# Last layer of a four-layer network: the channel mixing moved into the recurrence's function, products in PSUM, sums on GpSimd

**Profile.** One profiled execution on the slowest core, in us unless ns is written; L12 is line 12 of the kernel. 1 busy time (PEld: TensorE's weight loads), 2 busy tenths in 40 slices (PEclk: granted clock), 3 DMA queues, 4 the chain that ended last, 5 costly groups with the idle time before them and its releaser, 6 DMA issues. The chain is left out here.

```text
span 2721.5 us, 49199 instructions
## 1 busy us (share of the span) xinstructions
PE 2361.2 (87%) x16668; PEld 1392.6 (51%) x16668; DVE 1720.8 (63%) x4914; ACT 1321.8 (49%) x2678; POOL 881.4 (32%) x1044
## 2 busy tenths in 40 slices
PE   4589998998999999999999397899999995888965
PEld 2356766995666676666666265322222223233322
DVE  7646663222566666665666745678878854699994
ACT  2146664443666666665666433156666673321213
POOL 1036664442556733332333213011111110133340
PEclk9679998997999999999999678699999997989978
DMA  5211113103011100000000016111111100000001
GB/s 153 101 52 32 31 31 85 32 25 123 17 31 17 31 2 17 2 17 3 2 2 2 3 44 193 52 32 32 32 33 35 42 6 32 0 0 0 0 0 31
DMA packets 77830, 93.67 MB, mean 34 GB/s; under 512 B 10065, under 2 KB 56162, under 8 KB 75922
## 3 DMA queue, kind: packets, MB, share of 16 engines
q1 hardware_dynamic: 64098, 77.23, 9.4%
q0 software_dynamic: 13488, 13.28, 2.4%
HBM read 54.55 MB, written 35.53 MB: 33 GB/s over the span
## 5 line engine op out<-in xcount | busy, mean ns | idle before, releaser
L957 ACT ACTIVATE WA<-a_E 128x1024 f32<-128x1024 f32 (+3 forms) x384 | 301.3, 815 | 162.1 <-PE a_E L896 123.6
L613 ACT COPY a1b_PT<-a1b_T 128x512 f32<-128x512 f32 (+3 forms) x288 | 153.7, 534 | 206.8 <-PE a1b_T L524 206.8
L434 POOL TENSOR_SCALAR XR<-XR,a1b_rinv 128x384 f32<-128x384 f32 (+1 forms) x192 | 162.0, 856 | 268.3 <-DVE a1b_rinv L686 268.1
L514 PE MATMUL a1b_S<-a1b_Kf,a1b_Qf 64*128 64x512 f32 (+3 forms) x1164 | 243.0, 522 | 0.0
L539 PE MATMUL a1b_O<-a1b_PT,WA 128*64 128x128 f32 x3456 | 225.8, 277 | 14.8 <-ACT WA L617 14.8
L681 DVE COPY a1b_PT<-a1b_T 128x128 f32<-128x128 f32 (+3 forms) x288 | 140.5, 488 | 154.0 <-PE a1b_T L524 153.9
L872 PE MATMUL a_S<-a_KS,a_QS 54*128 54x512 bf16 (+3 forms) x768 | 205.3, 355 | 32.7 <-DVE a_mx L993 19.3
L539 PEld LDWEIGHTS a1b_O<-a1b_PT,WA 128*64 128x64 f32 x3456 | 186.0, 137 | 81.8 <-ACT a1b_PT L613 39.7
L434 POOL TENSOR_SCALAR WA<-WA,a1b_rinv 128x128 f32<-128x128 f32 (+1 forms) x194 | 121.5, 639 | 214.5 <-DVE a1b_rinv L686 214.5
L872 PEld LDWEIGHTS a_S<-a_KS,a_QS 54*128 54x128 bf16 x768 | 60.4, 94 | 236.9 <-DVE a_mx L993 132.0
L604 ACT ACTIVATE XR<-XR,a1b_nmax 128x384 f32<-128x384 f32 (+1 forms) x192 | 168.1, 881 | 3.1
(11 more groups left out here) (402 smaller groups left out, 5135.2 us busy)
## 6 DMA issues: line engine op xcount, KB each, us to landing
WA<-in_w SPq DMA_DIRECT2D x8, 1024.0 KB, 9.4
a_QS<-qstack SPq DMA_DIRECT2D x32, 216.0 KB
a_KS<-kstack SPq DMA_DIRECT2D x32, 216.0 KB
a1b_tb<-tab SPq DMA_DIRECT2D x12, 512.0 KB, 4.6
qstack<-f_parts SPq DMA_DIRECT2D x24, 256.0 KB, 4.0
kstack<-f_parts SPq DMA_DIRECT2D x24, 256.0 KB, 4.2
f_slots<-f1r_zrows SPq DMA_DIRECT2D x9, 516.0 KB, 6.5
f1t_xs<-f_slots SPq DMA_DIRECT2D x9, 516.0 KB, 6.0
```

Of the source, the lines that this page charges most:

```text
L434: pool.tensor_scalar(soft(i0, u), soft(i0, u), rinv[:, n:n + 1], 1.0, ALU.mult, ALU.mult).then_inc(n_sb, 1)
L514: pe.matmul(pS[k % NB][:, 0:hi - lo], Qf[half, b0 % 2, i0 * P:(i0 + 1) * P], Kf[half, b0 % 2, lo:hi], start=True, stop=True).then_inc(s_ps, 1)
L613: act.copy(PT[:, i % 2 * HG + u, lo:hi], pT[0][:, 0:hi - lo]).then_inc(t_sb_a, 1)
L957: act.activation(PT[:, q % NP, :, off:CH], pE[q % 2][:, :, off:CH], ACT.Exp).then_inc(e_sb, 1)
```

**Starting point.**

| what | us |
|---|---|
| time of the profiled execution, and its span in the trace | 2723.18, 2721.5 |
| busy over the whole span: PE, DVE, ACT, POOL | 2361.2, 1720.8, 1321.8, 881.4 |
| last layer norm done, first work of `wkv` | 2301.6 |
| first product of the recurrence (L2174) | 2343.39 |
| first product of sequences 1, 2 and 3 | 2420.23, 2502.64, 2584.82 |
| last backward scan done | 2652.62 |
| last addition into X by `wkv` done | 2677.68 |
| first and last work of `channel_mix` on VectorE | 2678.66, 2711.20 |
| issue of the store | 2712.0 |
| mean of a POOL sum (L1943), of a POOL product (L1945) | 2.189, 2.665 |

**Computes.**

```python
def _L3_attn_ref(x, ...):                      # B, T, D, H, K = 4, 1024, 128, 16, 8
    xc = depthwise_conv3(x)
    dx = xc - x
    t5 = jnp.tanh((x + dx * maa_x) @ maa_w1).reshape(B, T, 5, 32)
    m = jnp.einsum('btfc,fcd->fbtd', t5, maa_w2)
    xw, xk, xv, xr, xg = (x + dx * (maa_i + m[i]) for each i)
    r, k, v, g = xr @ Wr, xk @ Wk, xv @ Wv, jax.nn.silu(xg @ Wg)
    w_log = -jnp.exp(time_decay + jnp.tanh(xw @ decay_w1) @ decay_w2)
    # forward:  S = exp(w_log)[..., None] * S + k[..., None] * v[..., None, :];  y_f = r . S
    # backward: y_b = r . S;  S = exp(w_log)[..., None] * (S + k[..., None] * v[..., None, :])
    y = (y_f + y_b) * jax.nn.sigmoid(dx @ gate_w + gate_b)
    yn = groupnorm(y, groups of 8) * ln_w + ln_b
    return yn * g @ Wo

def _L3_ffn_ref(x, W_r, W_k, W_v, mu_r, mu_k):  # the channel mixing
    x_prev = x shifted by one token
    xr = mu_r * x + (1.0 - mu_r) * x_prev
    xk = mu_k * x + (1.0 - mu_k) * x_prev
    r = jax.nn.sigmoid(xr @ W_r.T)
    return r * (jnp.square(jax.nn.relu(xk @ W_k.T)) @ W_v.T)

xn = _layernorm(x)
x = x + _L3_attn_ref(xn, ...) + _L3_ffn_ref(xn, ...)
```

**Change tried.** The product of key and value is written back into the PSUM tile of the values instead of an SBUF tile, so a scan reads one PSUM and one SBUF operand, and TensorE may write the tile again only after both scans. The sum of the scans is made on GpSimd in every step. The eight chunks of the channel mixing become work inside `wkv`: five of them stand between the preparation steps of the first sequence, ahead of the first scan, and three behind the last scan, between the closing steps of the last sequence; `channel_mix` is not called for this layer any more. The chunks use the recurrence's PSUM tiles and SBUF tiles while it does not.

```diff
--- before.py
+++ after.py
-def wkv(nc, G, tag, w, spare):
+def wkv(nc, G, tag, w, mixer, spare):
...
-    kv, Sf, Ss, Sr = (tile(n, True) for n in ("kv", "Sf", "Ss", "Sr"))
+    Sf, Sr = (tile(n, True) for n in ("Sf", "Sr"))
+    Ss = tile("Ss")
...
-    pV = [ph.ps(f"V{i}", (P, T)) for i in range(2)]
+    pV = kv = [ph.ps(f"V{i}", (P, T)) for i in range(2)]
     pY = ph.ps("Y", (P, T))
     pC = [ph.ps(f"C{i}") for i in range(2)]
+    mw_r, mw_k, mw_v, mu_r, mu_k = mixer
+    EARLY = 5
+    SLOT = (0, 1, 2, 0, 1, 0, 1, 2)
+    LAST_IN = (None, None, None, 0, 1, 3, 4, 2)
+    mdx, mxr, mxk = (ph.sb(n, [P, 3, CH]) for n in ("mdx", "mxr", "mxk"))
+    mkr = [Sf[0][:, 0:CH], Sf[0][:, CH:T], Sf[1][:, 0:CH]]
+    mdelta = [Sr[0][:, 0:CH], Sr[0][:, CH:T], Sr[1][:, 0:CH]]
+    msig = [Sf[1][:, CH:T], Sr[1][:, CH:T], Ss[:, 0:CH]]
+    low = [t[:, 0:CH] for t in (*pV, pY)]
+    high = [t[:, CH:T] for t in (*pV, pY)]
+    l_dx, l_mixed, l_rk, l_relu, l_k2, l_sig, l_v, l_delta, l_tr, l_x = (
+        ph.sem(n) for n in ("ldx", "lmixed", "lrk", "lrelu", "lk2", "lsig", "lv", "ldelta", "ltr", "lx"))
     consts, ca_sb, x5_sb, dec_sb, xv_sb, rs_sb, g1_sb, g2_sb, gn_sb, yg_sb = (
         ph.sem(n) for n in ("consts", "casb", "x5sb", "decsb", "xvsb", "rssb", "g1sb", "g2sb", "gnsb", "ygsb"))
...
-    v_ps, kv_sb, scanned, sum_d, sum_p, sr_sb, y_ps, c_ps = (
-        ph.sem(n) for n in ("vps", "kvsb", "scanned", "sumd", "sump", "srsb", "yps", "cps"))
+    v_ps, kv_ps, scanned, sum_sb, sr_sb, y_ps, c_ps = (
+        ph.sem(n) for n in ("vps", "kvps", "scanned", "sumsb", "srsb", "yps", "cps"))
...
+
+    def tokens(c, by):
+        return XNT[:, c // 2, by + c % 2 * CH:by + (c % 2 + 1) * CH]
...
                         pool.wait_ge(emptied["r"], 2 * b + 2)
                     if n >= 2:
                         pool.wait_ge(y_ps, n - 1)
-                    if s:
-                        pool.wait_ge(sum_d, n // 2 + 1)
-                    else:
-                        pool.wait_ge(scanned, n + 1)
-                        pool.tensor_tensor(Ss[s][:, :], Sf[s][:, :], Sb[:, s, 1:T + 1], ALU.add).then_inc(sum_p, 1)
-                        pool.wait_ge(sum_p, n // 2 + 1)
-                    pool.tensor_tensor(Sr[s][:, :], Ss[s][:, :], r[b % 2][:, :], ALU.mult).then_inc(sr_sb, 1)
+                    pool.wait_ge(scanned, n + 1)
+                    if n:
+                        pool.wait_ge(sr_sb, n)
+                    pool.tensor_tensor(Ss[:, :], Sf[s][:, :], Sb[:, s, 1:T + 1], ALU.add).then_inc(sum_sb, 1)
+                    pool.wait_ge(sum_sb, n + 1)
+                    pool.tensor_tensor(Sr[s][:, :], Ss[:, :], r[b % 2][:, :], ALU.mult).then_inc(sr_sb, 1)
 
...
                 if n >= 2:
-                    pe.wait_ge(kv_sb, n - 1)
+                    pe.wait_ge(scanned, n - 1)
+                else:
+                    pe.wait_ge(l_x, EARLY - 1 + n)
                 for cut in cuts:
                     ins = pe.matmul(pV[n % 2][:, cut], w["Wv8"][:, v * P:(v + 1) * P], xv[b % 2][:, cut], start=True, stop=True)
                 ins.then_inc(v_ps, 1)
...
                 pe.wait_ge(sr_sb, n + 1)
-                if v == 0 and b:
-                    pe.wait_ge(yg_sb, b)
+                if v == 0:
+                    if b:
+                        pe.wait_ge(yg_sb, b)
+                    else:
+                        pe.wait_ge(l_x, 3)
                 for cut in cuts:
                     ins = pe.matmul(pY[:, cut], w["pick"][:, v * P:(v + 1) * P], Sr[v % 2][:, cut], start=(v == 0),
                                     stop=(v == HK - 1), skip_group_check=True)
                 ins.then_inc(y_ps, 1)
 
-            for kind in FIRST:
+            def both(kind, b):
                 for h in range(2):
-                    product(kind, 0, h)
+                    product(kind, b, h)
+
+            def first(c):
+                s = SLOT[c]
+                pe.wait_ge(l_mixed, c + 1)
+                if LAST_IN[c] is not None:
+                    pe.wait_ge(l_x, LAST_IN[c] + 1)
+                if c >= EARLY:
+                    if s < 2:
+                        pe.wait_ge(scanned, NS)
+                    else:
+                        pe.wait_ge(yg_sb, B)
+                pe.matmul(low[s], mw_k, mxk[:, s, :], start=True, stop=True)
+                pe.matmul(high[s], mw_r, mxr[:, s, :], start=True, stop=True).then_inc(l_rk, 1)
+
+            def second(c):
+                pe.wait_ge(l_k2, c + 1)
+                pe.matmul(low[SLOT[c]], mw_v, mkr[SLOT[c]], start=True, stop=True).then_inc(l_v, 1)
+
+            def turn(c):
+                s = SLOT[c]
+                pe.wait_ge(l_delta, c + 1)
+                for t in range(CT):
+                    ins = pe.transpose(high[s][:, t * P:(t + 1) * P], mdelta[s][:, t * P:(t + 1) * P], G["ident"][:, :])
+                ins.then_inc(l_tr, 1)
+
+            first(0)
+            both("t5a", 0)
+            first(1)
+            both("t5b", 0)
+            second(0)
+            both("gate", 0)
+            both("m_w", 0)
+            first(2)
+            both("m_k", 0)
+            turn(0)
+            second(1)
+            both("d1", 0)
+            both("m_v", 0)
+            turn(1)
+            second(2)
+            both("d2", 0)
+            first(3)
+            both("m_r", 0)
+            turn(2)
+            both("k", 0)
+            second(3)
+            both("m_g", 0)
+            first(4)
+            both("r", 0)
+            turn(3)
+            second(4)
+            both("g", 0)
+            turn(4)
             pe.wait_ge(consts, 3)
             values(0)
             for b in range(B):
@@ -2026,10 +2101,19 @@
                             product(kind, c, h)
                     if v:
                         add(n - 1)
+            first(5)
+            first(6)
             add(NS - 1)
-            for kind in ("cen", "var", "out"):
-                for h in range(2):
-                    product(kind, B - 1, h)
+            second(5)
+            both("cen", B - 1)
+            second(6)
+            first(7)
+            turn(5)
+            both("var", B - 1)
+            turn(6)
+            second(7)
+            turn(7)
+            both("out", B - 1)
 
         @block.scalar
         def _(act):
@@ -2076,13 +2160,34 @@
                 act.wait_ge(g1_sb, b + 1)
                 act.activation(sq[:, :], yc[:, :], ACT.Identity, bias=w["ln_b"], scale=w["ln_w"]).then_inc(g2_sb, 1)
 
+            def chunk(c):
+                s = SLOT[c]
+                act.wait_ge(l_rk, c + 1)
+                if c == EARLY:
+                    act.wait_ge(sum_sb, NS)
+                act.activation(mkr[s], low[s], ACT.Relu).then_inc(l_relu, 1)
+                act.wait_ge(l_relu, c + 1)
+                act.activation(mkr[s], mkr[s], ACT.Square).then_inc(l_k2, 1)
+                if c == EARLY + 1:
+                    act.wait_ge(y_ps, NS)
+                act.activation(msig[s], high[s], ACT.Sigmoid).then_inc(l_sig, 1)
+
             act.wait_ge(consts, 3)
             begin(0)
-            for kind in ("t5a", "t5b", "gate", "d1", "d2"):
-                evacuate(kind, 0)
+            chunk(0)
+            evacuate("t5a", 0)
+            evacuate("t5b", 0)
+            chunk(1)
+            evacuate("gate", 0)
+            chunk(2)
+            evacuate("d1", 0)
+            evacuate("d2", 0)
             decay(0)
-            for kind in ("k", "r", "g"):
-                evacuate(kind, 0)
+            chunk(3)
+            evacuate("k", 0)
+            chunk(4)
+            evacuate("r", 0)
+            evacuate("g", 0)
             for b in range(B):
                 if b + 1 < B:
                     begin(b + 1)
@@ -2103,7 +2208,10 @@
                     decay(b + 1)
                     for kind in ("k", "r", "g"):
                         evacuate(kind, b + 1)
+            chunk(5)
+            chunk(6)
             evacuate("cen", B - 1)
+            chunk(7)
             evacuate("var", B - 1)
             deviation(B - 1)
             shape(B - 1)
@@ -2160,10 +2268,53 @@
 
             dve.tensor_tensor(centre[:, :], G["ident"][:, :], w["mean8"], ALU.subtract).then_inc(consts, 1)
             dve.tensor_scalar(less[:, :], w["conv_w"][:, 1:2], -1.0, None, ALU.add).then_inc(consts, 1)
+            def interpolate(c):
+                s = SLOT[c]
+                if LAST_IN[c] is not None:
+                    dve.wait_ge(l_rk, LAST_IN[c] + 1)
+                dve.tensor_tensor(mdx[:, s, :], tokens(c, 1), tokens(c, 0), ALU.subtract).then_inc(l_dx, 1)
+                dve.wait_ge(l_dx, c + 1)
+                dve.scalar_tensor_tensor(mxr[:, s, :], mdx[:, s, :], mu_r, tokens(c, 0), ALU.mult, ALU.add)
+                dve.scalar_tensor_tensor(mxk[:, s, :], mdx[:, s, :], mu_k, tokens(c, 0), ALU.mult, ALU.add).then_inc(l_mixed, 1)
+
+            def weighed(c):
+                s = SLOT[c]
+                dve.wait_ge(l_v, c + 1)
```

(62 more changed lines are left out.)

**Effect.** Run time went down by 1.6%.

| kernel | median us | lowest to highest | ratio to before, 95% interval |
|---|---|---|---|
| before | 2722.48 (4 runs) | 2717.99 to 2723.5 | |
| after | 2678.81 (4 runs) | 2675.91 to 2681.27 | 0.9836, 0.982 to 0.9851 |

What follows compares the result with a forecast made beforehand. VectorE was taken to set the recurrence's pace, with TensorE's products then binding about half the steps of the first three sequences. Steps -28, behind -24 and ahead +15 summed to -37 us: 2685 us, range 2665 to 2703 us.

Steps and rivals of the forecast that it cites:

- The scans' waiting: In the 32 steps, scans with the product in PSUM run beside GpSimd: 29 x 0.75 us forward, a few backward, about 25 us.
- The sums: In the 32 steps, VectorE gives up 16 sums of scans to GpSimd, 1.15 us net each: 18 us more.
- 28 us won in the steps: Over the four sequences of the recurrence: 4 or 5 us won in each of the first three, 14 us in the last.
- 4 or 5 each: First three sequences: 4 or 5 us won in each, as TensorE's products become the bound in about half of their steps.
- its 43 us: VectorE time saved over the 32 steps: about 25 us in scans and 18 us in sums, not all ending the stage sooner.
- TensorE's products would bind about half of the steps: In the first three sequences: TensorE, busy for 69.9 of 79 us and running in order, becomes the bound in about half the steps.
- 15 us lost ahead of the scans: Ahead of the first scan: five mixing chunks cost TensorE 3.6 us each and find it nearly always busy; 15 us lost.
- 24 us won behind: From last scan to store: three mixing chunks go into the closing, 59 us become about 35; 24 us won.
- The way to the other side: Scans still exclude GpSimd; each moved sum holds VectorE 2 us instead of 1.15; about 2733 us; slower given 0.04.
- The two terms of the mixing in the sum: Channel mixing moved into `wkv`: 24 us won behind the last scan, 15 us lost ahead of the scans.

**Why the prediction was right, and in which terms it was off.**

The forecast was 2685 us, and 2678.8 us were measured: 43.7 us won instead of 37. The main cause was named: a VectorE scan with both operands in SBUF does not run while a GpSimd addition or product is at work, and a product kept in PSUM frees it. In the kernel before, a scan that started 0.25 us after a GpSimd product of 2.35 us took 4.25 us; 21 of its 64 scans were held so, and each ended 2.14 or 2.15 us after the GpSimd instruction that had been running. In the kernel after, every scan takes 2.26 to 2.29 us, also the 29 that started more than 0.25 us ahead of the end of a GpSimd instruction. With the product in PSUM alone the kernel was 25.6 us faster; with only the product put back into SBUF, the finished kernel took 2714.9 us instead of 2678.8. TensorE's granted clock in the 32 steps also was higher in the kernel after (0.95 against 0.88), but that is not the source of the gain: VectorE was busy for 294.2 of the 309.2 us before, and its waiting for TensorE rose.

The Trainium skill, page "SBUF — State Buffer", section "Who interferes with whom", says that a VectorE instruction with two SBUF inputs contends with a GpSimd instruction that reads SBUF, by an exclusive lock, and that one with at most one SBUF input, outside the modes in which VectorE uses two ports, does not. These traces agree in both directions: a scan held by GpSimd (4.25 us), a GpSimd product held by a scan (4.20 us instead of 2.35), and no scan held with one operand in PSUM.

Term by term:

- **The scans' waiting was put at 25 us; it was 31.0 us.** The forecast took 0.75 us for each of 29 forward scans, from the mean of a window that left out three of the 32, and only "a few" us for the backward ones. Over all 32 steps the forward scans gave 24.9 us (98.1 to 73.2) and the backward ones 6.1 us (78.6 to 72.5).
- **The sums were counted as 18 us of VectorE time, at 1.15 us each.** They were 19.6 us, at 1.225 us each. That they left VectorE is right, but they alone brought nothing: with all sums on GpSimd and the product still in SBUF the kernel was 9.5 us slower. With the product in PSUM they shortened the steps by 6.7 us. The rest went into waiting for TensorE, which rose from about 12 us with the product in PSUM alone to about 23 us with the sums moved too, and into VectorE additions with two SBUF operands, which now meet GpSimd more often (from 1427 to 1927 ns, 3.0 us for the six of them).
- **28 us won in the steps; 32.1 us measured:** the first three sequences became 6.9, 5.5 and 4.5 us shorter where 4 or 5 each was forecast, the last one 15.1 us where 14 was forecast. VectorE was busy for 48.5 us less instead of 43, and its waiting for TensorE rose by 16 us, from 11.1 to 27.1; the forecast had cut its 43 us by 15. That these two agree is in part luck, because the forecast gave its 4 or 5 us for a sequence without working them out. The reason given, that TensorE's products would bind about half of the steps, holds for some of them. In the third sequence VectorE waited for TensorE in four of the eight steps. In three of the four TensorE was busy nearly throughout (13.74 of 13.97 us in the second, where VectorE waited 6.65 us, 8.94 of 8.94 in the third, 8.71 of 8.71 in the seventh); in the first it was busy for 7.02 of 14.29 us, so there VectorE waited for one late result and not for TensorE's total work. The fifth and sixth steps ran in 7.0 us each without a wait, though TensorE was busy for 6.11 and 7.02 us of them.
- **15 us lost ahead of the scans; 12.1 us measured.** TensorE's busy time there rose by 13.3 us (36.9 to 50.2) and not by the 18 us that five times 3.6 us make, at a granted clock of 0.94 instead of 0.88, and its pauses shrank from 4.8 to 3.6 us. How much of the difference is the clock was not measured.
- **24 us won behind; 22.5 us measured.** The first closing step was to be delayed by 4 us and was delayed by 5.7. Two interpolations with two SBUF operands met the last sum and product on GpSimd and took 5.2 us instead of 1.5, and TensorE made the products of these two chunks ahead of the gather that the closing needs: the gather started 6.0 us after GpSimd had its operand ready (2638.88 against 2632.90 us).
- **The way to the other side** (scans still exclude GpSimd although one operand is in PSUM, 2733 us) did not come about, and it was priced too high. With the product in SBUF and all sums on GpSimd the steps were only 4.8 us longer than before, where 14 us were given, and with the mixing added that kernel took 2714.9 us, still not slower than before. It also put 22 us lost ahead of the scans where the forecast's own sum has 15, and no measured row shows 22: every kernel with the mixing in `wkv` lost 12.1 us there. The two terms of the mixing in the sum (24 won, 15 lost) make 9 us; alone it won 8.7.

**What to carry to other kernels.**

Before work is moved from VectorE to GpSimd, look whether the VectorE instructions beside it read two SBUF tiles: if they do, the move may bring nothing or cost (here +9.5 us), and if one of those operands can stay in PSUM, that alone may bring more than the move (here -25.6 us for three lines). A group whose mean is well above its own shortest duration (here 3064 against 2290 ns), with almost no idle time ahead of it, is the sign in the profile. When the waiting is gone, the next limit is found step by step: which result the step waits for, and whether the engine that makes it had a pause in that step. TensorE's busy share over a whole sequence shows neither.

**What the runs showed of the hardware that was not expected.**

- A scan of 128 x 1024 float32 takes the same time with its second operand in PSUM (2287 ns) as undisturbed from SBUF (2290 ns), and an elementwise product takes as long when it writes back into the PSUM tile that it reads (1220 ns) as when it writes to SBUF (1213 ns).
- VectorE and GpSimd, where they exclude each other, alternate, and both are slowed: with the product in SBUF and all sums on GpSimd, the mean GpSimd product rose from 2635 to 2941 ns and the mean backward scan from 2458 to 2851 ns.
- The granted clock of TensorE in the second step of a sequence, with the same work, differed between executions and between sequences of one execution, from 0.78 to 1.00, and the step took from 13.97 to 11.12 us accordingly. TensorE had pauses just ahead of it in all of them (3.05 to 5.76 us busy in stretches of 6.64 to 8.54 us). Why the clock fell later in some of them was not tried.
